# First rows copied up front, two maxima of head 4 computed earlier, and the last FFN weight loads spaced by one group each

## The diff under test

The four first-row copies stand together in front of the exponentials; before, two of them stood behind the first two exponentials. The high part of the last rotated pair (`rope_high(3)`) moves from in front of the exponentials to behind the first step's four exponentials and `v_high(3)`; `rope_high(2)` moves ahead of `v_high(0)` and `t2_rows(0)`. Two tiles of head 4's maxima are computed before the first transpose of maxima, and reduced by VectorE after `silu(1)`; the 16 steps then hold 46 tiles for maxima in place of 48, spread as `MAX_COUNT` says: one fewer in steps 0, 1, 4 and 7, one more in steps 2 and 8. The loads of the FFN weight groups 4, 5, 6 and 7 waited for 3, 6, 9 and 12 pieces to be split; now they wait for 3, 12, 15 and 18.

```diff
--- before.py
+++ after.py
@@ -32,7 +32,6 @@
 BANKS = 5
 DEN = 5
 PARTS = [(0, 0), (0, 1), (1, 0)]
-INIT = 4
 EARLY = 2
 
 
@@ -80,9 +79,10 @@
 
 
 AFTER_QK = [("v", 0, 0), ("max", 0, 0), ("v", 0, 1), ("max", 0, 1), ("max", 1, 0), ("t2", 0), ("max", 1, 1), ("v", 1, 0), ("max", 2, 0), ("v", 1, 1),
-            ("max", 2, 1), ("max", 3, 0), ("v", 2, 0), ("max", 3, 1), ("t2", 1), ("v", 2, 1), ("mt", 0), ("v", 3, 0), ("v", 3, 1)]
+            ("max", 2, 1), ("max", 3, 0), ("v", 2, 0), ("max", 3, 1), ("t2", 1), ("v", 2, 1), ("max", 4, 0), ("mt", 0), ("v", 3, 0), ("v", 3, 1)]
 PV_TURN = [0, 2, 2, 2, 2, 2, 2, 2, 2, 2, 2, 2, 2, 2, 2, 2]
-MAX_COUNT = [7, 7, 6, 6, 6, 6, 2, 5, 3]
+LOAD_AFTER = (3, 12, 15, 18)
+MAX_COUNT = [6, 6, 7, 6, 5, 6, 2, 4, 4]
 SUM_TURNS = [(0, 0), (0, 1), (1, 0), (1, 1), (2, 0), (2, 1), (3, 0)]
 SUM_STEP = {2: (0, 0), 4: (0, 1), 6: (1, 0), 8: (1, 1), 11: (2, 0), 14: (2, 1), 15: (3, 0)}
 MT_STEP = {1: 2, 2: 5, 3: 9}
@@ -118,7 +118,7 @@
 def block_max(b, t):
 
     counts = MAX_COUNT[b] if b < len(MAX_COUNT) else 0
-    first = INIT * TT + sum(MAX_COUNT[:b])
+    first = sum(use[0] == "max" for use in AFTER_QK) * 2 + sum(MAX_COUNT[:b])
     units = [divmod(first + i, TT) for i in range(counts)]
     return units[t * counts // TT:(t + 1) * counts // TT]
 
@@ -367,8 +367,8 @@
             sp.wait_ge(pick_in, 16)
             sp.wait_ge(sum_read, 8)
             load_group(2)
-            for g in range(4, GROUPS):
-                sp.wait_ge(g_lo, 3 * (g - 4) + 3)
+            for g, parts in zip(range(4, GROUPS), LOAD_AFTER):
+                sp.wait_ge(g_lo, parts)
                 load_group(g)
             for m in range(KT):
                 sp.wait_ge(y_set, m + 1)
@@ -863,9 +863,9 @@
                 rope_bias(n + 1, 1)
             rope_bias(3, 0)
             rope_bias(3, 1)
+            rope_high(2)
             v_high(0)
             t2_rows(0)
-            rope_high(2)
             act.wait_ge(emb_step, 8)
             act.wait_ge(normed, KT)
             residual_bias(0)
@@ -891,9 +891,8 @@
                     act.wait_ge(rows_set, HT)
                     act.sem_inc(bank_free[k], 1)
 
-            first_row(0)
-            first_row(1)
-            rope_high(3)
+            for j in range(HT):
+                first_row(j)
 
             def exponentials(h, k):
 
@@ -929,10 +928,9 @@
                     if b > 3:
                         act.wait_ge(sum_done, HT * ((b - 3) // 2) + j + 1)
                     exponentials(h, k)
-                    if b == 0 and j < 2:
-                        first_row(j + 2)
                 if b == 0:
                     v_high(3)
+                    rope_high(3)
                 if b in OUT_STEP:
                     output_high(OUT_STEP[b])
                 if b == 8:
@@ -1204,7 +1202,7 @@
                 nc.vector.tensor_tensor(y[:, 1, at], bank[k][:, 0:KT], vec("t2_b2")[:, at], ALU.add).then_inc(bank_free[k], 1)
 
             for kind, *which in AFTER_QK:
-                if kind == "max":
+                if kind == "max" and which[0] < HT:
                     for t in range(2):
                         head_max(which[0], 2 * which[1] + t)
                 if (kind, *which) == ("t2", 1):
@@ -1214,6 +1212,10 @@
                     dve.wait_ge(z_set, 2)
                     dve.sem_inc(bank_free[k], 1)
             silu(1)
+            for kind, *which in AFTER_QK:
+                if kind == "max" and which[0] == HT:
+                    for t in range(2):
+                        head_max(which[0], 2 * which[1] + t)
 
             def invert_sums(g, part):
```

## The computation

```python
q, k, v = (nx @ wq + bq), (nx @ wk + bk), (nx @ wv + bv)      # 512 x 512 a core, 16 heads of 32
q = q * c + _rotate_half(q) * si
k = k * c + _rotate_half(k) * si
scores = jnp.einsum('bshd,bthd->bhst', q, k) / jnp.sqrt(jnp.float32(HEAD_DIM))
probs = jax.nn.softmax(scores, axis=-1)
attn = jnp.einsum('bhst,bthd->bshd', probs, v).reshape(b, s, D_MODEL)
x = x + attn @ wo + bo
nx = _ada_rmsnorm(x, time_emb, w_norm2, t2_w1, t2_b1, t2_w2, t2_b2)
gate = jax.nn.gelu(nx @ w_gate, approximate=False)            # 512 x 2048
ff = gate * (nx @ w_up) @ w_down
return x + ff
```

## The kernel as it stood

| what | value |
|---|---|
| times of three runs | 310.35, 294.28 and 310.5 us (median 310.35) |
| the profiled execution's own time | 296.88 us |
| its span on the slowest core (core 5) | 295.1 us (all cores: 291.3 to 295.1) |
| TensorE busy | 261.8 us, 89% of the span |
| VectorE busy | 171.6 us, 58% |
| ScalarE busy | 134.4 us, 46% |
| GpSimd busy | 59.1 us, 20% |
| granted TensorE clock over the span, core 5 | 0.961 |
| share of TensorE in the chain that ended last | 61% |

### Its profile

How to read it: one execution, slowest core, us unless ns; L and a number is a source line. 1 busy time by engine, 2 the same in 40 slices (tenths; PEclk the granted TensorE clock), 3 DMA queues, 4 the chain that set the end, 5 groups by cost and what they waited for, 6 DMA issues and landing times.

```text
span 295.1 us, 3784 instructions; the slowest of 8 cores (291.3 to 295.1 us)
## 1 busy us (share of the span) xinstructions
PE 261.8 (89%) x1376; PEld 112.6 (38%) x1376; DVE 171.6 (58%) x269; ACT 134.4 (46%) x206; POOL 59.1 (20%) x67
## 2 busy tenths in 40 slices
PE   0156959999969999989998999999999999999995
PEld 0126443443422323222234443444444444444442
DVE  0265687996828888858386699852535261621113
ACT  1441666343475556697677427622425251511110
POOL 1001010003973457679600010000000000000000
PEclk9999957989997999999999899989999999999999
DMA  6999999450337039200041050764000000000003
GB/s 100 310 348 330 351 330 248 126 142 14 108 88 234 1 96 290 78 19 2 1 170 45 2 213 0 243 212 187 0 2 0 0 1 2 0 1 2 0 0 142
DMA packets 8130, 32.75 MB, mean 111 GB/s; under 512 B 1168, under 2 KB 4752, under 8 KB 6032
## 3 DMA queue, kind: packets, MB, share of 16 engines
q1 hardware_dynamic: 7536, 31.98, 34.5%
q10 hardware_dynamic: 576, 0.52, 0.7%
HBM read 27.92 MB, written 1.05 MB: 98 GB/s over the span
## 4 chain that ended last, share of the span: by engine, by line
PE 61%; DVE 8%; issue 3%; POOL 3%; ACT 3%; ACTq 0%; POOLq 0%; DVEq 0%
PE pair L747 14%; PE ring L485 13%; PE pair L485 12%; PE ring L613 4%; PE pair L584 4%; PE pair L636 4%; PE pair L582 3%; PE pair L621 3%; DVE mx L1184 2%; PE pair L704 1%; DVE attn_area L1246 1%; PE ring L704 1%; ACT qhl L902 1%; PE pair L500 1%; DVE x2T L1376 1%
## 5 line engine op out<-in xcount | busy, mean ns | idle before, releaser
L1184 DVE TENSOR_REDUCE mx<-pair 128x1 f32<-128x512 f32 x64 | 40.0, 682 | 13.2 <-PE pair L582 13.1
L747 PE MATMUL pair<-hT,attn_area 128*128 128x512 f16 x192 | 44.2, 383 | 0.0
L485 PE MATMUL pair<-nx,attn_area 128*128 128x512 f16 x168 | 38.5, 385 | 1.2 <-DVE nx L1120 0.7
L485 PE MATMUL ring<-nx,attn_area 128*128 128x512 f16 x168 | 37.4, 379 | 0.0
L747 PEld LDWEIGHTS pair<-hT,attn_area 128*128 128x128 f16 x192 | 18.9, 99 | 23.0 <-issue 1.7
L902 ACT ACTIVATE probs<-pair 128x512 f32<-128x512 f32 x40 | 22.1, 602 | 11.2 <-PE pair L584 8.3
L485 PE MATMUL ring<-nx,wqkvo 128*128 128x512 f16 x96 | 24.3, 420 | 2.6 <-DVE nx L1120 2.5
L987 ACT CAST hT<-qb 128x512 f16<-128x512 f32 x16 | 9.9, 618 | 32.9 <-DVE qb L1352 32.2
L485 PEld LDWEIGHTS pair<-nx,attn_area 128*128 128x128 f16 x168 | 16.3, 99 | 22.5 <-issue 2.8
L485 PEld LDWEIGHTS ring<-nx,attn_area 128*128 128x128 f16 x168 | 16.5, 98 | 19.8
L582 PE MATMUL pair<-attn_area 96*128 96x512 f16 x64 | 21.0, 390 | 2.1 <-ACTq L892 1.9
(11 more groups left out here) (167 smaller groups left out, 378.4 us busy)
## 6 DMA issues: line engine op xcount, KB each, us to landing
mods_w<-in_gud SPq DMA_DIRECT2D x4, 1536.0 KB, 8.7
mods_w<-in_t SPq DMA_DIRECT2D x1, 3072.0 KB, 16.2
stage<-in_gud SPq DMA_DIRECT2D x2, 1536.0 KB, 7.8
probs<-in_gud SPq DMA_DIRECT2D x2, 1536.0 KB, 8.5
attn_area<-qhl SPq DMA_DIRECT2D x20, 128.0 KB, 2.6
probs<-in_w_proj SPq DMA_DIRECT2D x4, 512.0 KB, 10.4
mods_w<-in_t SPq DMA_DIRECT2D x1, 2048.0 KB, 19.2
attn_area<-in_wqkvo SPq DMA_DIRECT2D x2, 1024.0 KB, 23.8
```

Of the source, the lines that this page charges most:

```text
L485: mm = nc.tensor.matmul(ps, lhs(p, k), rhs(q, k), start=(k == 0 and p + q == 0), stop=(k == KT - 1 and (p, q) == PARTS[-1]))
L747: mm = nc.tensor.matmul(bank[m], wdn[:, f // GF % 4, p, f % GF, m * P:(m + 1) * P], hT[:, q, f % 3, :], start=(f == 0 and p + q == 0), sto ...
L1184: nc.vector.tensor_reduce(mx[:, h, t:t + 1], bank[n], AX_X, ALU.max).then_inc(bank_free[n], 1)
```

## Measured

Faster: a run takes 0.91% less time than it did.

The changed kernel takes 292.66 us (median of 18 runs), the kernel before beside it 295.17 us (median of 18). The ratio is 0.9909, with a 95% interval of 0.9884 to 0.9933: faster by 0.9%, about 2.7 us. Both medians include a few executions at a lower granted clock, up to 329.01 us, which the ratio leaves out.

A forecast was written before the change was run, and what follows sets the result against it. TensorE, busy for 89% of the span, was taken to set the end. The terms -1.9 - 0.5 + 0.5 - 0.6 = -2.5 us, set beside the lowest time before, 294.28 us, gave 292.0 us; range 289.0 to 296.5 us.

The forecast's parts named there:

- The row copies: Start of the attention: all four copies up front free the bank before the first exponential, ending TensorE's 1.91 us wait: -1.9 us.
- The two tiles of head 4's maxima computed earlier: Attention: they cost nothing in VectorE's 4.15 us idle time and take two 0.65 us reductions from the steps: perhaps -0.5 us.
- The late cast: Attention: last rotated pair cast some 4 us later, its stacking landing just before head 8 needs it: cost 0 to 1 us.
- The FFN loads: FFN: loads one group apart may avoid or merely move the clock dip of 1.3 us; half counted, -0.6 us.
- The rival that I named: FFN: each later spaced load brings its own 1.3 us dip; two, with a 2 us head 8 wait, give 296.5 us.

## Looking back

### Why the prediction was right in sum and off in its parts

I forecast 292.0 us and faster by about 2.5 us; measured were 292.66 us and about 2.7 us. The direction, the range and the sum held. That the sum came so near is luck: most terms were mis-sized, one gain was left out, and the gains of the parts do not add up in the slowest core.

**The main cause of the outcome** is the end of a wait of TensorE, 1.9 us long, at the first step of the attention, and of a drop of its clock behind that wait. With the four row copies alone put in front of the exponentials, and the last rotated pair's cast behind them, the kernel took 293.91 us against 297.74 us, ratio 0.9873. The second cause, about half as large, is the spacing of the FFN loads: alone 295.4 us against 297.74 us, ratio 0.9928. Against both works, as far as the runs tell, the late cast of the last rotated pair: with it put back ahead of the exponentials, the changed kernel took 291.71 us in place of 293.47 us (ratios 0.9824 and 0.9868, whose intervals overlap).

**The row copies: forecast -1.9 us, the whole wait for the bank of the transposed maxima.** The wait went, but the order gave only about 1.05 us over the first four steps (19.6 to 18.55 us, cores at full clock); in place of the one wait stand four of 0.2 to 0.3 us. What I left out was the clock, and with it the copies alone gave 3.8 us, twice the term. In the kernels that have the wait of 1.9 us (the kernel before, the one with only the loads changed, the one with only `rope_high(2)` moved), 15 of 24 cores show TensorE at half its full clock, 1.2 of 2.4 GHz, for about 3.4 us soon behind it. The first four steps take 20.9 to 21.2 us on them, against 19.6 us on the nine others, so it costs 1.4 us. In the five kernels that have the copies in front, 2 of 40 cores show one in this stretch, and on both TensorE had just waited 1.3 to 1.4 us for head 8's stacking, the DMAs that copy the last rotated pair into the operands of the scores. The Trainium skill (TensorE: Matmul & The Clock Gate, Part 1) says that an idle array falls to 1.2 GHz and comes back after sustained work, and that the moment differs from run to run because the chip's watch does not start with the kernel. On the last point the traces agree: the same idle time of 1.9 us brought the stretch on some cores and not on others.

**The two tiles of head 4's maxima computed earlier: forecast -0.5 us.** The last 12 of the 16 attention steps went from 40.87 to 40.29 us net, 0.58 us. Both the kernel with only the row copies and the one with only `rope_high(2)` moved kept 40.87 us, and the loads come later, so by exclusion this is the early tiles and their new spread over the steps. They were not run alone.

**The step that I did not price: `rope_high(2)`, the high part of the third rotated pair, made earlier.** It gave 0.75 us net between the first scores and the first transpose of maxima, shown alone (296.65 us against 297.74 us). GpSimd was behind with its rotation products there, and the negated maxima stood behind them in its queue.

**The late cast: forecast a cost of 0 to 1 us, "just before head 8 needs it".** The cost was mis-sized: undoing it gave about 1.3 us by the ratios (1.1 us by the means of the runs), where I had taken 0.5 us. What failed is that the stacking lands in time. After the change core 1 waited 1.69 us for head 8's tile and core 3 1.13 us, the other six 0.18 to 0.25 us, since the last stacking DMA lands 0.1 us before the tile, and TensorE is there before it. On the two late cores one stacking DMA had landed 3.5 to 4.1 us after its issue, others take about 2.6 us, and the next one took 1.6 and 2.2 us to issue. The time of the kernel is that of the slowest of eight cores, so one late core in eight can be enough. With the copies alone moved and the cast behind the first step too, no core waited more than 0.1 us. There TensorE comes to head 8's tile 10.1 us after the first exponential's tile, when the last DMA has just landed; in the changed kernel it is there after 9.5 us. So of the late cast's cost nothing shows without the other pieces.

**The FFN loads: forecast -0.6 us, half of a dip of the clock of 1.3 us.** Mis-sized: alone they gave about 2.1 us. I read the dip from one core's two windows, and the sequel at 0.97 (1.4 us lost on that core in all) and the other cores, four of which lost 2.8 us, were left out. In the traces of the four kernels with the old loads 32 of 32 cores ran at 0.8125 of full clock in the FFN, at a cost of 1.4 to 2.8 us each, 2.3 us on the mean; in the four with the spaced loads 22 of 32 cores showed no such stretch and the mean is 0.46 us. The rival that I named, a dip behind each spaced load, is real, but only on some cores: two cores of the kernel with the loads alone paid 2.2 us so. Not every such stretch follows a load: on 6 of the 10 cores that have one the first began 2.6 to 5.7 us before the first spaced load was issued, with none of the core's own loads in flight. That the spacing saves the clock is shown; that a load sets the stretch off is not. The Trainium skill (TensorE: Matmul & The Clock Gate, on the peak-current limiter) says that 13/16 of the clock is granted to a whole die once three of its cores run dense matmuls, and that this holds while the load lasts. The level is that of the traces, 0.8125. That it holds while the load lasts is not what they show: with 103 us of unbroken matmuls in the FFN on all cores it lasted 3.9 to 15.1 us, and on 22 of the 32 cores with the spaced loads it did not come at all. Here the measurement decides.

**The sum.** The parts add up to more than the whole: 0.9902 for the change without its loads times 0.9928 for the loads is 0.983, and the whole measured 0.9868 on the chip of the parts and 0.9909 over the first runs. The intervals allow some of this. The spans of the cores, over the runs that the ratios count, show where the rest goes. The mean core gains 2.8 us by the change without its loads, 1.5 us by the loads and 4.7 us by the whole, so there the parts add up. The slowest core gains 3.1, 2.3 and 4.0 us: it is another core from run to run, and what one of eight loses hides what the others have gained. The row copies alone (0.9873) even did better than the attention part that has them in it (0.9902), though their intervals overlap. In the trace of that part all eight cores have a half-level stretch near 155 to 160 us, in the trace of the copies two. What was too much in the copies' order and too little in the clock, with one gain and a part of a cost left out, made up for each other.

**What stays open:** why 2 to 8 of eight cores show a half-level stretch near 155 to 160 us in otherwise like kernels. In all eight traces and on every core TensorE stands idle for 0.98 us there, before the first gate and up products, and on 29 of 64 cores the stretch begins there, between 0.1 us before and 1.0 us behind the end of that idle time. That gap was not taken away in any run. Open too is why six cores of the first profiled kernel had an early stretch at 0.8125 that began between 58 and 61 us, in a part that the change doesn't touch, and none of after had it (in the six traces of the experiments cores 4 to 7 always had it, cores 0 to 3 never). What limits the clock in the FFN was seen only through the timing of the loads; what sets a stretch off, and which property of the loads lengthens it, wasn't tried.

### What to carry to other kernels

Price an idle gap of TensorE at its length plus the clock that may follow it, and look for both on every core, since the slowest of eight decides: here a wait of 1.9 us was worth 1.05 us of order, and 1.4 us more on the 15 of 24 cores whose clock fell behind it. Loads that are only needed late, issued close together beside dense matmuls (here 3.4 and 8.1 us apart), can cost clock though TensorE never waits; space them (here 14.5 and 15.5 us apart) and read the granted clock, not the busy share. When a piece of work is moved off the front of a queue, ask who waits for it at the end of its chain: a chain that ended 0.2 us late on six cores was 1.1 and 1.7 us late on the other two.

### What the runs showed of the hardware that I had not expected

- The granted clock has a third value beside full and half, 0.8125, and it comes to groups of cores: in the FFN with the old loads cores 0 to 3 always had it for 15.1 us, cores 4 to 7 for 7.6 to 10.9 us, alike in pairs (4 and 5, 6 and 7).
- That stretch outlasts the load that goes before it: 0.81 in a window with a DMA share of 0.04, and in another kernel 0.82 with 0.01. It can also come before the load: 0.86 in a window with a DMA share of 0.00, 2.6 us before the first spaced load. It is not the core's own traffic at that moment.
- Issuing one of the stacking DMAs (128 KB) took 2.17 us on core 1 after the change and 1.58 us on core 3, where the others took 0.58 to 0.62 us. Those are the two cores that were late at head 8. With the cast put back in front three cores had an issue of 1.5 to 1.6 us too, and none was late.
- A wait of 1.3 to 1.4 us of TensorE was followed by half the clock on two cores, while one of 1.69 us on another was not.
